# A gated graph layer on one core: x held as two parts, and a raw ring of four 2 MB slots

### What does this kernel compute?

```python
# x: 8192 x 128, adj: 8192 x 8192, w: 8192, W_agg: 128 x 128, all float32
agg = relu((adj @ x) @ W_agg)
s = sigmoid(w)[:, None]
y = x + s * agg + (1.0 - s) * x
out = (y - mean(y)) / sqrt(var(y) + 1e-5)      # over the 128 features
```

### What was edited?

The float32 copy of x goes; x comes in eight pieces of 512 KB through two staging slots, and only its high and low parts stay. GpSimd adds the two parts again to give the residual of each block. The raw ring has four slots of 2 MB, each filled by one DMA that holds two groups (16 KB in a partition's row). The rings of high and low parts keep their size. The first 2 MB is cut after 512 KB, and the last one before its last 512 KB.

```diff
+LOAD_GROUPS = 2
+LOAD_CHUNKS = LOAD_GROUPS * GROUP_CHUNKS
+LOAD = LOAD_CHUNKS * BLOCK
+LOADS = CHUNKS // LOAD_CHUNKS
+SLOTS = 4
+X_CHUNKS = 8
+X_SLOTS = 2
...
-        adj_raw = sbuf("adj_raw", [P, RING, GROUP])
+        adj_raw = sbuf("adj_raw", [P, SLOTS, LOAD])
...
-        x_all = sbuf("x_all", [P, CHUNKS, D])
+        x_stage = sbuf("x_stage", [P, X_SLOTS, X_CHUNKS, D])
+        residual = sbuf("residual", [P, TILES, D])
...
-                sp.wait_ge(low_ready, ROUND_CHUNKS * (round_ - 1) + GROUP_CHUNKS * (slot + 1))
+                sp.wait_ge(low_ready, LOAD_CHUNKS * (SLOTS * (round_ - 1) + slot + 1))
...
+            def load(round_, slot):
+                sp.dma_start(adj_raw[:, slot, :], adj_loads[round_ * SLOTS + slot])\
+                  .then_inc(adj_landed[slot], 16)
...
+            def load_x(n):
+                if n >= X_SLOTS:
+                    sp.wait_ge(x_low_ready, X_CHUNKS * (n - X_SLOTS + 1))
...
+            for n in range(LOADS):
+                if n % X_AHEAD_OF == 0:
+                    load_x(n // X_AHEAD_OF)
+                if n == 0:
+                    load_pieces(0, 0, EDGE * BLOCK, first_piece_landed)
+                    continue
+                if n >= SLOTS:
+                    free_slot(n // SLOTS, n % SLOTS)
+                load(n // SLOTS, n % SLOTS)
...
-            load_pieces(BLOCKS * GROUPS - 1, RING - 1, last_piece_landed)
+            load_pieces(end, SLOTS - 1, LOAD - EDGE * BLOCK, last_piece_landed)
...
             def mix(b, tile_by_tile=False):
+                dve.wait_ge(residual_ready, b + 1)
...
-                        rows[:, t, :], x_all[:, b * TILES + t, :], keep[:, b, t:t + 1],
+                        rows[:, t, :], residual[:, t, :], keep[:, b, t:t + 1],
...
+        @block.gpsimd
+        def _(pool):
+            for b in range(BLOCKS):
+                if b == 0:
+                    pool.wait_ge(x_low_ready, CHUNKS)
+                else:
+                    pool.wait_ge(mixed_ready, b)
+                tiles = slice(b * TILES, (b + 1) * TILES)
+                nc.gpsimd.tensor_tensor(residual[:, :, :], x_high[:, tiles, :].bitcast(F32),
+                                        x_low[:, tiles, :].bitcast(F32), ALU.add)\
+                    .then_inc(residual_ready, 1)
```

More of the change, by code:

```diff
@@ L50 @@
 ROUNDS = GROUPS // RING
-ROUND_CHUNKS = RING * GROUP_CHUNKS
 EDGE = 2
-assert BLOCKS % 2 == 0 and GROUPS % RING == 0
-X_LOADS = [(0, 8, 0), (8, 16, 1), (16, 32, 3), (32, 48, 6), (48, 64, 9)]
-X_SPLITS = [(0, 2, 0), (2, 8, 1), (8, 16, 2), (16, 32, 3), (32, 48, 6), (48, 64, 10)]
+LOAD_GROUPS = 2
[3 more added lines that the diff above has]
+SLOTS = 4
+SLOT_ROUNDS = LOADS // SLOTS
+assert BLOCKS % 2 == 0 and GROUPS % RING == 0 and LOADS % SLOTS == 0
+X_CHUNKS = 8
+X_PIECES = CHUNKS // X_CHUNKS
+X_SLOTS = 2
+X_FIRST = 2
+X_GROUPS = X_CHUNKS // GROUP_CHUNKS
+X_AHEAD_OF = X_GROUPS // LOAD_GROUPS
 COPY_AT = RING
@@ L71, with build @@
 STORE_AT = 3 * RING + 3
[L74 to L83, removed]
+def build(nc, adj_loads, x_rows, gate_w, w_agg, out_rows):
     with ExitStack() as ctx:
@@ L128, in build @@
         agg = psum("agg", [P, TILES, BLOCK])
-        adj_landed = [semaphore(f"adj_landed{s}") for s in range(RING)]
+        adj_landed = [semaphore(f"adj_landed{s}") for s in range(SLOTS)]
         first_piece_landed = semaphore("first_piece_landed")
         last_piece_landed = semaphore("last_piece_landed")
-        x_landed = [semaphore(f"x_landed{n}") for n in range(len(X_LOADS))]
+        x_landed = [semaphore(f"x_landed{s}") for s in range(X_SLOTS)]
         weights_landed = semaphore("weights_landed")
@@ L148, in build @@
         gated_ready = semaphore("gated_ready")
+        residual_ready = semaphore("residual_ready")
         mixed_ready = semaphore("mixed_ready")
@@ L169, in free_slot, with load_pieces @@
             def free_slot(round_, slot):
-                sp.wait_ge(low_ready, ROUND_CHUNKS * (round_ - 1) + GROUP_CHUNKS * (slot + 1))
-            def load_group(round_, slot):
-                sp.dma_start(adj_raw[:, slot, :], adj_groups[round_ * RING + slot])\
+                sp.wait_ge(low_ready, LOAD_CHUNKS * (SLOTS * (round_ - 1) + slot + 1))
+            def load(round_, slot):
+                sp.dma_start(adj_raw[:, slot, :], adj_loads[round_ * SLOTS + slot])\
                   .then_inc(adj_landed[slot], 16)
-            def load_pieces(group, slot, first_landed):
-                cut = EDGE * BLOCK
-                sp.dma_start(adj_raw[:, slot, 0:cut], adj_groups[group, :, 0:cut])\
+            def load_pieces(round_, slot, cut, first_landed):
+                n = round_ * SLOTS + slot
+                sp.dma_start(adj_raw[:, slot, 0:cut], adj_loads[n, :, 0:cut])\
@@ L182, in load_pieces @@
                   .then_inc(first_landed, 16)
-                sp.dma_start(adj_raw[:, slot, cut:GROUP], adj_groups[group, :, cut:GROUP])\
+                sp.dma_start(adj_raw[:, slot, cut:LOAD], adj_loads[n, :, cut:LOAD])\
                   .then_inc(adj_landed[slot], 16)
[L186 to L194, removed]
-                    continue
-                if g >= RING:
-                    free_slot(g // RING, g % RING)
-                load_group(g // RING, g % RING)
@@ L199, in _ @@
-            end = BLOCKS * ROUNDS - 1
-            with sp.Fori(ROUNDS, end) as r:
-                for s in range(RING):
+            def load_x(n):
+                if n >= X_SLOTS:
+                    sp.wait_ge(x_low_ready, X_CHUNKS * (n - X_SLOTS + 1))
+                b0, b1 = n * X_CHUNKS // TILES, (n + 1) * X_CHUNKS // TILES
+                sp.dma_start(
+                    x_stage[:, n % X_SLOTS, :, :].rearrange("p (b t) d -> p b (t d)", t=TILES),
+                    x_rows[b0:b1].rearrange("b p n -> p b n"))\
+                  .then_inc(x_landed[n % X_SLOTS], 16)
@@ new lines, in _ @@
+            for n in range(LOADS):
[3 more added lines that the diff above has]
+                    load_pieces(0, 0, EDGE * BLOCK, first_piece_landed)
+                    continue
+                if n >= SLOTS:
+                    free_slot(n // SLOTS, n % SLOTS)
+                load(n // SLOTS, n % SLOTS)
+            end = BLOCKS * SLOT_ROUNDS - 1
+            with sp.Fori(SLOT_ROUNDS, end) as r:
+                for s in range(SLOTS):
@@ L202, in _ @@
                     free_slot(r, s)
-                    load_group(r, s)
-            for s in range(RING - 1):
+                    load(r, s)
+            for s in range(SLOTS - 1):
                 free_slot(end, s)
-                load_group(end, s)
-            free_slot(end, RING - 1)
-            load_pieces(BLOCKS * GROUPS - 1, RING - 1, last_piece_landed)
+                load(end, s)
+            free_slot(end, SLOTS - 1)
+            load_pieces(end, SLOTS - 1, LOAD - EDGE * BLOCK, last_piece_landed)
@@ L220, in _, with split_high, split_group @@
         def _(act):
[L221 to L233, removed]
+            def split_high(ring_slot, slot, part_of, first, end):
+                raw = part_of * GROUP_CHUNKS
+                nc.scalar.activation(adj_high[:, ring_slot, first * BLOCK:end * BLOCK],
+                                     adj_raw[:, slot, (raw + first) * BLOCK:(raw + end) * BLOCK],
+                                     ACT.Copy).then_inc(high_ready, end - first)
+            def split_group(b, g, has_before, in_pieces=False, early=None,
+                            ends_load=True):
+                n, part_of = divmod(g, LOAD_GROUPS)
+                round_ = b * SLOT_ROUNDS + n // SLOTS
+                slot = n % SLOTS
+                if early is not None:
+                    act.wait_ge(early, 16)
                 else:
@@ L236, in split_group, with split_x_high @@
                 if has_before:
-                    act.wait_ge(group_used, RING * (round_ - 1) + slot + 1)
-                split_high(slot, 0, EDGE if in_pieces else GROUP_CHUNKS)
+                    act.wait_ge(group_used, RING * (b * ROUNDS + g // RING - 1) + g % RING + 1)
+                split_high(g % RING, slot, part_of, 0, EDGE if in_pieces else GROUP_CHUNKS)
                 if in_pieces:
-                    if lands is not None:
+                    if early is not None and ends_load:
                         act.wait_ge(adj_landed[slot], 16 * (round_ + 1))
[L243 to L249, removed]
+                    split_high(g % RING, slot, part_of, EDGE, GROUP_CHUNKS)
+            def split_x_high(n, first=0, end=X_CHUNKS):
+                act.wait_ge(x_landed[n % X_SLOTS], 16 * (n // X_SLOTS + 1))
+                nc.scalar.activation(x_high[:, n * X_CHUNKS + first:n * X_CHUNKS + end, :],
+                                     x_stage[:, n % X_SLOTS, first:end, :], ACT.Copy)\
+                  .then_inc(x_high_ready, end - first)
             def copy_y(b, parity, first, end):
@@ L306, in stream_block @@
                     ends = last_block and g >= GROUPS - RING
```

(47 more changed lines are left out.)

### What does the profiler show before the change?

One profiled execution on the slowest core, in us unless ns is written; L12 is line 12 of the kernel. 1 busy time (PEld: TensorE's weight loads), 2 busy tenths in 40 slices (PEclk: granted clock), 3 DMA queues, 4 the chain that ended last, 5 costly groups with the idle time before them and its releaser, 6 DMA issues.

```text
span 782.8 us, 10406 instructions
## 1 busy us (share of the span) xinstructions
PE 732.9 (94%) x3200; PEld 586.6 (75%) x3200; DVE 647.3 (83%) x591; ACT 553.1 (71%) x430; POOL 0.2 (0%) x4
## 2 busy tenths in 40 slices
PE   4889999899999999999999999999999999999995
PEld 3668777677778888778677788877778677786774
DVE  4977877878799888878878898888878888879795
ACT  5776767667687776767768686776777667767674
POOL 0000000000000000000000000000000000000000
PEclk9999999999999999999999999999999999999999
DMA  9999999999999999999999999999999999999991
GB/s 353 411 373 373 338 349 360 332 353 355 358 399 360 391 369 364 355 365 345 353 365 340 374 410 350 367 352 388 336 358 347 363 344 360 384 347 354 371 331 64
DMA packets 41883, 277.08 MB, mean 354 GB/s; under 512 B 4624, under 2 KB 4752, under 8 KB 9360
## 3 DMA queue, kind: packets, MB, share of 16 engines
q1 hardware_dynamic: 39424, 272.91, 92.4%
q10 hardware_dynamic: 2448, 4.03, 1.4%
HBM read 272.73 MB, written 4.19 MB: 354 GB/s over the span
## 4 chain that ended last, share of the span: by engine, by line
DMA 46%; DVE 21%; ACT 15%; PE 11%; issue 5%; SPq 1%; ACTq 0%; DVEq 0%
DMA adj_raw<-adj_groups 46%; DVE adj_low L346 19%; ACT adj_high L224 14%; PE y_acc L492 11%; DVE rows L371 1%; SPq L174 0%; ACT rows L282 0%; DVE stats L380 0%; ACTq L238 0%; DVEq L343 0%; PE agg L463 0%; DVE x_low L360 0%; DVE factor L415 0%; DVE square L409 0%; DVE rstd L418 0%
## 5 line engine op out<-in xcount | busy, mean ns | idle before, releaser
L346 DVE TENSOR_TENSOR adj_low<-adj_raw,adj_high 128x2048 fp32r<-128x2048 f32 (+1 forms) x261 | 583.5, 2250 | 117.6 <-ACT adj_high L224 116.2
L224 ACT ACTIVATE adj_high<-adj_raw 128x2048 fp32r<-128x2048 f32 (+1 forms) x261 | 491.2, 1886 | 198.9 <-DMA adj_raw<-adj_groups 178.3
L492 PE MATMUL y_acc<-adj_high,x_high 128*128 128x512 f32 x1024 | 408.7, 399 | 41.7 <-DVE adj_low L346 41.0
L492 PE MATMUL y_acc<-adj_low,x_high 128*128 128x512 f32 x1024 | 400.4, 391 | 0.0
L492 PE MATMUL y_acc<-adj_high,x_low 128*128 128x512 f32 x1024 | 400.0, 391 | 0.0
L492 PEld LDWEIGHTS y_acc<-adj_high,x_high 128*128 128x128 f32 x1024 | 192.7, 188 | 107.7 <-DVE adj_low L346 58.4
L492 PEld LDWEIGHTS y_acc<-adj_high,x_low 128*128 128x128 f32 x1024 | 192.8, 188 | 41.3
L492 PEld LDWEIGHTS y_acc<-adj_low,x_high 128*128 128x128 f32 x1024 | 192.9, 188 | 37.2
L282 ACT ACTIVATE rows<-rows,shift,rstd 128x128 f32<-128x128 f32 x62 | 25.6, 483 | 15.7 <-DVE shift L421 15.7
L371 DVE SCALAR_TENSOR_TENSOR rows<-x_all,keep,rows 128x128 f32<-128x128 f32 x64 | 18.1, 346 | 4.9 <-ACT rows L270 4.9
L463 PEld LDWEIGHTS agg<-weights,y_t 128*128 128x128 f32 x128 | 16.6, 191 | 2.2 <-issue 1.0
(11 more groups left out here) (19 smaller groups left out, 26.2 us busy)
## 6 DMA issues: line engine op xcount, KB each, us to landing
adj_raw<-adj_groups SPq DMA_DIRECT2D x254, 1024.0 KB, 7.1
out_rows<-rows ACTq DMA_DIRECT2D x15, 256.0 KB, 6.8
x_all<-x_rows SPq DMA_DIRECT2D x3, 1024.0 KB, 10.6
adj_raw<-adj_groups SPq DMA_DIRECT2D x4, 512.0 KB, 6.2
x_all<-x_rows SPq DMA_DIRECT2D x2, 512.0 KB, 5.6
out_rows<-rows SPq DMA_DIRECT2D x1, 256.0 KB, 2.0
weights<-w_agg ACTq DMA_DIRECT2D x1, 64.0 KB, 4.0
gate_logits<-gate_w ACTq DMA_DIRECT2D x1, 32.0 KB, 2.9
```

Of the source, the lines that this page charges most:

```text
L224: nc.scalar.activation(adj_high[:, slot, part], adj_raw[:, slot, part], ACT.Copy)\
L346: nc.vector.tensor_tensor(adj_low[:, slot, part], adj_raw[:, slot, part], adj_high[:, slot, part].bitcast(F32), ALU.subtract)\
L492: last = nc.tensor.matmul(y_acc[:, parity, :], x_part[:, chunk, :], adj_part[:, g % RING, part], start=(chunk == 0 and n == 0), stop=(chun ...
```

### How fast was the old version?

| what | value |
|---|---|
| time, median of 3 runs | 791.86 us (782.53 to 798.61) |
| the profiled execution: time / span | 782.53 us / 782.8 us |
| PE busy | 732.9 us (94%) |
| DVE busy | 647.3 us (83%) |
| ACT busy | 553.1 us (71%) |
| POOL busy | 0.2 us |
| bytes moved, mean rate | 277.08 MB, 354 GB/s |
| DMA share of 16 engines, 100 to 700 us | 0.96 in each 100 us |
| granted TensorE clock, 0 to 760 us | 1.00 |

### What did the forecast say?

The prediction took the stream of adj as the bound, with TensorE close behind: 792 us less 26 us from a faster stream, plus 3 us at the end and 1 us from staging, about 770 us; range 747 to 796 us.

### Faster or slower?

Change in run time: -5.5%.

The changed kernel takes 745.65 us in the median (745.14 to 746.41, 4 runs), against 791.11 us (782.53 to 798.61, 4 runs) for the kernel before: a ratio of 0.9451, with a 95% interval of 0.94 to 0.9502. The ratio is of the faster runs alone, as 798.61 us lies over 1.5% above the fastest run of its kernel. The spread fell from 16 us to 1.3 us. The profiled execution has a span of 743.8 us.

A forecast was written before the change was run, and what follows sets the result against it.

The forecast's parts named there:

- a deeper ring lifts the stream's rate: Raw ring of adj: doubling it to 8 MB puts more bytes in flight and raises the mean rate, 3.3% or 26 us.
- TensorE's 735 us: TensorE over the whole kernel: 1024 chunks about 696 us, with second products, first landing and end about 735 us, the floor.
- a mean rate of 354 going to about 366 GB/s: Stream of adj: the mean rate rises this much, taking 3.3%, or 26 us, off 792 us.
- the idle 4%: DMA engines during the adj stream: some 4% of their time is idle and can be filled.
- over 5 MB in flight: Raw ring of adj: with 8 MB, over 5 MB in flight, against 2.5 MB out of 4 MB before.
- the stream's wander: Stream of adj before the change: its rate wanders between 332 and 413 GB/s though the DMA engines are busy.
- The rival I gave: Stream of adj: busy engines already show the memory's limit, depth and size change nothing, 796 us; within 2% had chance 0.41.
- the halving of the small completion packets and of the row packets: Loads of adj: half as many loads halve their 16 completion packets each and perhaps the row packets; no separate size given.
- 3 us at the end for the 2 MB grain: End of the kernel: ScalarE starts on 2 MB instead of 1 MB, costing about 3 us.
- 1 us on the staging: First block: x staging waits in the load queue behind more than 4 MB in flight, costing 1 us.

### Why the prediction missed: the stream was short of requests, not of bandwidth

**Main cause.** In the kernel before, a raw slot goes round in a loop: issue, landing (7.1 us in the median), ScalarE's high part (1.92 us), VectorE's low part (2.29 us), next issue. The chain of waits before shows one such turn (start us, us, what), from one issue to the low part that allows the next into the same slot:

```profile
410.44 7.40 DMA adj_raw<-adj_groups
...
418.00 1.93 ACT adj_high L224
...
420.12 1.14 DVE rows L371 x4
421.26 2.20 DVE adj_low L346
```

The sum of the steps is 7.1 + 1.92 + 2.29 = 11.3 us. Read from the trace over 216 loads from the 25th on, a turn takes 11.83 us in the mean: 6.75 us to the landing, 1.92 and 2.29 us for the two parts, and 0.87 us between the steps, the hold-ups by the epilogue included, such as the mix of 1.14 us in the chain above. Four loads in 11.83 us are one in 2.96 us. TensorE, without a wait, takes a group in 2.78 us: a block of 16 groups has a period of 44.43 us in the kernel after (44.43 / 16). The difference, 0.18 us for each of 256 loads, is 46 us, which is the gain that was measured, 45 us.

So four loads of 1 MB are too few. The sum shows too that a fifth is enough: with five allowed, a landing of 7.16 us gives a turn of 11.8 us, or 2.36 us for a load, well under TensorE's 2.78 us. This is shown by runs: with eight slots of 1 MB, of which at most five were asked for or unread at a time, the kernel took 742.12 us, with all eight 742.44 us, and with four slots of 1 MB (and x staged and added again on GpSimd, as in the change) 789.24 us. With the layer norm and the mix left out as well and four slots it still took 779.08 us, so the epilogue's hold-ups are the small part.

**Direction and mechanism.** I forecast faster, because a deeper ring lifts the stream's rate. That held. But at the 770 us that I forecast the stream would still have been the limit, with TensorE's 735 us a floor well below it; in fact TensorE became the limit. The time, 745.65 us, lies under my range of 747 to 796 us, and the gain of 45 us is over twice the forecast 21 us.

**The step that failed** is the term "a mean rate of 354 going to about 366 GB/s". I took the DMA engines' busy share of 0.96 as nearly full, so that only the idle 4% could be filled and a little be saved on small packets. What the runs showed in its place: the mean rate became 373 GB/s, all that TensorE takes, and the stream, once it is fed, carries 421 GB/s: six slices of the kernel with eight 1 MB slots show it, at 1.01 busy share. I had left out the turn of a slot, which set the rate.

The busy share hides this because the packets themselves take longer where fewer bytes are asked for. The median 8 KB packet takes 309 ns in every kernel with such packets. From 16 to 40 us of the kernel before the mean is 314 ns and none takes over 409 ns; from 200 to 700 us the mean is 345 ns and 7.8% do. With eight slots it is 314 ns and 0.1% from 60 to 150 us, while the ring fills, and 332 ns and 4.9% from 200 to 700 us, when TensorE holds the stream back. Why these packets are slow is open. It is not only that the engines were idle just before: in the kernel before 133 of some 2490 slow packets start after a quarter of a microsecond in which the engines were less than half busy (53% of the packets that start so are slow), and about 1530 after one in which they were over 95% busy (6% of the packets that start so). What in the memory or the engines makes them slow was not tested.

I also estimated over 5 MB in flight. From 100 to 700 us the change has 3.4 MB of loads under way in the mean, as the ring is full; the kernel before had 2.3 MB.

The profile before held the hint: 411 GB/s in its second slice, and 416 GB/s from 16 to 30 us, when loads of x stood in the queue beside those of the ring. I read the 411 as the stream's wander (and gave 413 as its top, where the page has 411); it was near its capacity. The rival I gave, that busy engines show the memory's limit, so that nothing is gained (796 us), fell with the same number. The Trainium skill, "HBM Reference", section "Specifications (TRN2)", says that a core streaming alone measures well above its share of 358 GB/s, about 425 GB/s, bounded by its 16 DMA engines. The trace agrees, with 421 to 422 GB/s in those slices.

**Packets.** I credited the halving of the small completion packets and of the row packets with part of the gain. They bring none: with the same 8 MB in eight slots of 1 MB and 8 KB rows the kernel took 742.44 us, and with 2 MB loads made of 8 KB rows 745.78 us.

**Costs.** I put 3 us at the end for the 2 MB grain and 1 us on the staging. The grain costs 3.2 us (745.65 against 742.44 us), but at the start: as the ring is full at the end, the coarser last loads have landed by the time that TensorE wants them. The handling of x, staging and re-add together, with the ring of before left the time where it was: a ratio of 0.9995, with an interval of 0.9946 to 1.0044.

**TensorE's floor.** I gave 735 us. Sixteen blocks of 44.43 us are 710.8 us, the first matmul starts at 9.5 us and 9.4 us follow the last one of the stream: 729.7 us. The rest of the 743.8 us span, 14.1 us, lies in the first block, in which x has to come in beside adj. TensorE waits 9.9 us for data there, and most of the other 4 us are matmuls that follow each other at 0.43 us in place of 0.23 us, at the start and after a wait of 3.05 us that ended at 30.08 us. From 30 to 33 us the granted clock is 0.50, the level of 1.2 GHz. The window from 30 to 40 us, after:

```profile
30.00:40.00 10.00, 9.92 (x37) 8.11 (x38) 8.97 (x5) 8.42 (x7) 0.00 (x0) 0.84 0.97 387
```

With eight slots (span 740.2 us) 10.5 us of the 14.1 us remain. TensorE's waits for data are 6.5 us there, and matmuls 0.43 us apart stand at the start alone, for nearly as long in all. So the 3.2 us that the 2 MB grain costs are waits for data. My floor counted too little for the first block.

### What carries over to other kernels?

For a streamed ring, add up one slot's turn (issue to landing, plus every stage that must end before the slot is free, plus what lies between them), divide by the time in which the consumer takes one load, and have more slots than that quotient: here 11.83 / 2.78 = 4.3, and four were too few where five were enough. Count what a turn really brings: 2 MB loads held to 5 MB brought 4 MB in 12.82 us and took 850.98 us, 1 MB loads held to the same 5 MB 742.12 us. The landing time in the sum is not a constant (6.75 us in the mean before, 9.5 us for the 2 MB loads after), so take it from the kernel at hand.

A busy share of DMA engines near 1 does not say that the stream is at its limit: compare its steady rate with the rate of a stretch in which more is asked for, often the start. If the two differ (here 352 to 375 against 416 GB/s), depth may be missing; here one more megabyte was enough.

### What did the runs show of the hardware?

Row packets of 16 KB against 8 KB took 1.1% less for a byte in the packet records (611 against 2 x 309 ns) and changed nothing in the time (745.65 against 745.78 us), with several loads under way.

The GpSimd re-add of a block's rows of x, a sum of two 128x512 tiles, took 1.29 us in the first block, where it started while VectorE was idle, and 3.27 to 3.29 us in all others, where VectorE's 2.29 us subtraction was already running. In the first block it was VectorE that paid: two subtractions issued at 59.18 us, during the re-add, took 5.14 us together, where two others took 4.50 us. The timeline after, for GpSimd in the first block and in a later one, and for VectorE next to the one and to the other (start us, us, engine, line, operation, idle time before):

```profile
58.68 1.29 POOL L517 TENSOR_TENSOR residual<-x_high,x_low 128x512 f32<-128x512 f32 x1 [58.23 <-DVE x_low L353]
...
399.01 3.27 POOL L517 TENSOR_TENSOR residual<-x_high,x_low 128x512 f32<-128x512 f32 x1 [41.16 <-DVE rows L364]
```

```profile
59.18 5.14 DVE L337 TENSOR_TENSOR adj_low<-adj_raw,adj_high 128x2048 fp32r<-128x2048 f32 x2 [0.58 <-ACT adj_high L210]
...
398.85 2.29 DVE L337 TENSOR_TENSOR adj_low<-adj_raw,adj_high 128x2048 fp32r<-128x2048 f32 x1
...
401.95 0.36 DVE L381 TENSOR_TENSOR mean_gap<-stats 128x4 f32<-128x4 f32 x1
```

VectorE's subtraction ends at 401.14 us and GpSimd's add 1.14 us later, at 402.28 us, as if it had started only then (the profile's times on GpSimd are rough); the small VectorE subtraction at 401.95 us, which takes 166 ns on average before the change, ends at 402.31 us, just after it. The Trainium skill, "SBUF — State Buffer", section "Summary: rules for kernel authors", says that when a VectorE operation has two SBUF inputs and the GpSimd operation reads SBUF, the second one to issue waits until the first is done. The rows above agree. Here it costs nothing that shows, as the sum is used some 40 us later and VectorE has slack.
